# G u as three fp32r products of split operands, placed behind the first chunk of W1

### Which function is being tuned?

```python
# layer 0, per graph; w = row weights, softmax over the nodes
w = inv_scale * mask * einsum('bid,bid->bi', q, adj @ (k * mask))
x = layernorm(x + softmax(w)[:, :, None] * (x @ Wv))
# layer 1: out = Dn * H (Be * H^T (x W^T)) + b,  H = (adj != 0),  called G (x W^T) below
h = relu(G @ (x @ W1.T) + b1)
h = layer_norm(h) * gamma + beta
y = G @ (h @ W2.T) + b2 + x
x = layernorm(x + y)
```

### What was edited?

G u of the group before is computed as three fp32r products of split operands instead of one fp32 product. The high parts of u and gp are copied by ScalarE, the low parts subtracted by POOL. The product stands behind W1's chunk 0 and the transpose of w instead of ahead of chunk 0, in the same two banks as before. On VectorE the softmax maximum goes ahead of the final sum, and on POOL the product of adjacency and mask waits for low x.

```diff
+        u_hi, u_lo = sb("u_hi", [P, GR, D], F32R), sb("u_lo", [P, GR, D], F32R)
+        gp_hi, gp_lo = sb("gp_hi", [P, GR, N], F32R), sb("gp_lo", [P, GR, N], F32R)
...
+            def c2_split_product(g):
+
+                pe.wait_ge(s["gp_lo_ready"], g.n + 1)
+                pe.wait_ge(s["h_ready"], g.n * HC + HC)
+                for k in range(GR):
+                    pe.wait_ge(s["u_lo_ready"], g.n * GR + k + 1)
+                    mm = split_product(ps_c2[:, k, :], (gp_hi[:, k, :], gp_lo[:, k, :]),
+                                       (u_hi[:, k, :], u_lo[:, k, :]), True, True)
+                mm.then_inc(s["c2_done"], GR)
...
                 s_product(n, ps_s)
-                if last:
-                    pe.wait_ge(s["h_ready"], last.n * HC + HC)
-                    c2_product(last, ALL, ps_c2)
                 w1_product(g, (0,))
                 w_transpose(n)
+                if last:
+                    c2_split_product(last)
                 w1_product(g, (1,))
...
+            def u_high(g, ks):
+                part = slice(ks[0], ks[-1] + 1)
+                act.wait_ge(s["u_ready"], g.n * GR + ks[-1] + 1)
+                wait(act, s["c2_done"], g.n * GR)
+                nc.scalar.copy(u_hi[:, part], u[:, part]).then_inc(s["u_hi_ready"], len(ks))
+
+            def gp_high(g):
+                act.wait_ge(s["gp_ready"], g.n + 1)
+                wait(act, s["c2_done"], g.n * GR)
+                nc.scalar.copy(gp_hi[:], gp[:, g.par]).then_inc(s["gp_hi_ready"], 1)
...
-            def step(g, n, m, old):
+            def step(g, n, m, last, old):
                 t_copy(n)
+                if last:
+                    u_high(last, HALVES[0])
                 zt_high(g)
+                if last:
+                    u_high(last, HALVES[1])
                 if old:
                     final_norm(old)
                 hidden(g, 0)
+                if m:
+                    gp_high(g)
                 softmax_exp(n)
...
                 dots(n)
+                softmax_max(n)
                 if last:
                     final_sum(last, read=read)
-                softmax_max(n)
                 hidden_low(g, 0)
...
             def masked_adj(m):
                 pool.wait_ge(am_loaded[m.par], 16 * AM_LOADS * (m.half + 1))
                 wait(pool, s["w_ready"], m.n)
+                if m.n > 1:
+                    pool.wait_ge(s["xt_lo_ready"], m.n + 1)
...
+            def u_low(g, ks):
+                part = slice(ks[0], ks[-1] + 1)
+                pool.wait_ge(s["u_hi_ready"], g.n * GR + ks[-1] + 1)
+                wait(pool, s["c2_done"], g.n * GR)
+                Q.tensor_tensor(u_lo[:, part], u[:, part], u_hi[:, part].bitcast(F32), ALU.subtract).then_inc(
+                    s["u_lo_ready"], len(ks))
+
+            def gp_low(g):
+                pool.wait_ge(s["gp_hi_ready"], g.n + 1)
+                wait(pool, s["c2_done"], g.n * GR)
+                Q.tensor_tensor(gp_lo[:], gp[:, g.par], gp_hi[:].bitcast(F32), ALU.subtract).then_inc(
+                    s["gp_lo_ready"], 1)
...
                 if last:
                     hidden_rstd(last)
-                    pool.wait_ge(s["u_ready"], last.n * GR + GR)
+                    for ks in HALVES:
+                        u_low(last, ks)
                 r_scale(n)
                 base_rows(g)
+                if m:
+                    gp_low(g)
                 square_pair(g, 0)
```

More of the change, by code:

```diff
@@ L161, in build_program @@
             zt_hi_ready zt_lo_ready h_ready h_hi_ready h_lo_ready sq_ready q1_ready q_ready ssq_ready
-            hmu2_ready hvar_ready hve_ready rs_ready u0_ready u_ready
+            hmu2_ready hvar_ready hve_ready rs_ready u0_ready u_ready u_hi_ready u_lo_ready gp_hi_ready gp_lo_ready
             base_ready f_ready st2_ready mv2_ready ve2_ready rstd2_ready nmr2_ready y_ready y2_ready
@@ L577, in _ @@
             nc.scalar.copy(w2_hi[:, :, 0:D], w2_c[:]).then_inc(s["w2_hi_ready"], 1)
-            step(Group(0, 0), Group(0, 1), Group(0, 2), None)
-            step(Group(0, 1), Group(0, 2), Group(0, 3), None)
+            step(Group(0, 0), Group(0, 1), Group(0, 2), None, None)
+            step(Group(0, 1), Group(0, 2), Group(0, 3), Group(0, 0), None)
             for it in range(1, NG // 2 - 1):
                 for k in range(2):
-                    step(Group(it, k), Group(it, k + 1), Group(it, k + 2), Group(it - 1, k))
-            step(Group(0, NG - 2), Group(0, NG - 1), None, Group(0, NG - 4))
+                    step(Group(it, k), Group(it, k + 1), Group(it, k + 2), Group(it - 1, k + 1), Group(it - 1, k))
+            step(Group(0, NG - 2), Group(0, NG - 1), None, Group(0, NG - 3), Group(0, NG - 4))
             end = Group(0, NG - 1)
```

### Where does the old version spend its time?

How to read it: one execution, slowest core, us unless ns; L and a number is a source line. 1 busy time by engine, 2 the same in 40 slices (tenths; PEclk the granted TensorE clock), 3 DMA queues, 4 the chain that set the end, 5 groups by cost and what they waited for, 6 DMA issues and landing times. The chain is left out here.

```text
span 414.0 us, 7788 instructions
## 1 busy us (share of the span) xinstructions
PE 400.1 (97%) x2648; PEld 360.4 (87%) x2648; DVE 327.9 (79%) x1082; ACT 258.2 (62%) x457; POOL 207.7 (50%) x174
## 2 busy tenths in 40 slices
PE   8999999999999999999999999999999999999893
PEld 7788989899898989889898998889899898989681
DVE  2576778797888879788787978879797887877775
ACT  3457465666857566674866668476576747655573
POOL 0565546464654646255454636446364564744242
PEclk9999999999999999999999999999999999999998
DMA  8822406142241615025161323416132151510002
GB/s 268 284 76 43 162 3 203 53 128 88 64 181 52 203 53 167 38 75 182 52 202 52 103 106 71 182 52 203 53 105 102 63 193 51 154 51 27 23 29 102
DMA packets 19487, 44.48 MB, mean 107 GB/s; under 512 B 4340, under 2 KB 4468, under 8 KB 19444
## 3 DMA queue, kind: packets, MB, share of 16 engines
q1 hardware_dynamic: 19160, 43.20, 32.1%
q10 hardware_dynamic: 288, 0.79, 0.5%
HBM read 35.56 MB, written 8.42 MB: 106 GB/s over the span
## 5 line engine op out<-in xcount | busy, mean ns | idle before, releaser
L263 PE MATMUL ps<-w_hi,h_lo 128*128 128x258 f32 x256 | 74.0, 289 | 0.0
L263 PE MATMUL ps<-w_hi,h_hi 128*128 128x258 f32 x256 | 73.0, 285 | 0.0
L263 PE MATMUL ps<-w_lo,h_hi 128*128 128x258 f32 x256 | 72.3, 282 | 0.0
L692 DVE TENSOR_TENSOR h_lo<-h,h_hi 128x512 fp32r<-128x512 f32 x64 | 56.9, 889 | 18.8 <-ACT h_hi L498 18.5
L495 ACT ACTIVATE h<-ps,vec_cols 128x512 f32<-128x512 f32 x64 | 43.5, 680 | 34.6 <-PE ps L263 33.6
L930 POOL TENSOR_TENSOR q<-sq 128x512 f32<-128x512 f32 x31 | 44.4, 1433 | 38.6 <-ACT sq L502 38.6
L925 POOL TENSOR_TENSOR base<-x,b_half 128x1024 f32<-128x1024 f32 x16 | 38.7, 2420 | 49.6 <-DVE f L735 48.7
L263 PE MATMUL ps<-zt_hi,w_lo 128*128 128x512 f32 x128 | 55.9, 437 | 0.0
L263 PE MATMUL ps<-zt_hi,w_hi 128*128 128x512 f32 x128 | 50.9, 398 | 0.0
L263 PE MATMUL ps<-zt_lo,w_hi 128*128 128x512 f32 x128 | 50.6, 395 | 0.0
L514 ACT ACTIVATE x<-r,nmr,rstd 128x256 f32<-128x256 f32 x64 | 33.3, 591 | 26.5 <-DVE nmr L681 26.5
(11 more groups left out here) (108 smaller groups left out, 996.4 us busy)
## 6 DMA issues: line engine op xcount, KB each, us to landing
xt_in<-in_xt SPq DMA_DIRECT2D x16, 512.0 KB, 7.8
x_in<-in_x SPq DMA_DIRECT2D x16, 512.0 KB, 7.5
out_x<-y SPq DMA_DIRECT2D x15, 512.0 KB, 2.6
at_in<-in_adj_t SPq DMA_DIRECT2D x16, 256.0 KB, 5.6
a_in<-in_adj SPq DMA_DIRECT2D x16, 256.0 KB, 5.7
mask_in<-in_nodemask SPq DMA_DIRECT2D x16, 256.0 KB, 6.5
dn_rows<-dn_dram SPq DMA_DIRECT2D x16, 256.0 KB, 4.6
f<-in_w_t SPq DMA_DIRECT2D x2, 512.0 KB, 9.0
```

Source lines behind the costliest of these rows:

```text
L263: mm = nc.tensor.matmul(o, w[a], m[b], start=first and j == 0, stop=last and j == 2)
L692: V.tensor_tensor(h_lo[:, hc, :], h[:, hc, :], h_hi[:, hc, :].bitcast(F32), ALU.subtract).then_inc(s["h_lo_ready"], 1)
```

### How long did it take before?

| | |
|---|---|
| median of 3 executions | 417.88 us (416.91 to 418.67) |
| profiled execution, its own time and its span | 415.76 us, 414.0 us |
| busy share PE, PEld, DVE, ACT, POOL | 97%, 87%, 79%, 62%, 50% |
| TensorE's granted clock | 0.995 of full |
| starts of the final sum f in two steps one after the other | 200.01 and 224.02 us |
| idle time of PE by the waits, all together | under 8 us of 414.0 |

### Faster or slower?

| | before | after |
|---|---|---|
| median of 4 executions | 418.08 us (416.91 to 418.67) | 431.12 us (431.0 to 431.66) |
| profiled span | 414.0 us | 429.3 us |
| busy PE, DVE, POOL | 97%, 79%, 50% | 94%, 81%, 61% |
| most steps (distance of two starts of f) | 24.01 us | 25.32 us |

The account below looks back on a forecast made before the run. TensorE was taken to bind with VectorE 0.17 us behind; VectorE's longer loop, with TensorE's saving lost in waits, would add about 10 us over 14 steps: 428 us, 80% range 412 to 440.

Parts of the forecast that it names:

- TensorE binds but VectorE is only 0.17 us behind: Steady stretch: TensorE's matmuls run without idle time in a 24.0 us step; low x ends 0.17 us before its product starts.
- the twelve fp32r products save 0.29 us a step: G u on TensorE: 1.89 us as eight fp32 passes, about 1.60 as twelve fp32r; 4 us over 14 steps.
- f ends about 1.5 us later: G u ends behind W1's first chunk (about 1.6 us), so f ends about 1.5 us later and POOL's base waits for it.
- the first low h is thereby freed by 0.9 us: VectorE: the low part of h's first block is no longer held up, giving back 0.9 us.
- what base would hold: POOL's base, 2.4 us, falls on VectorE's second low h and holds it about 1.4 us.
- squares the third for up to 1.2: POOL: G's new low part, about 1.2 us, pushes the first squares onto the third low h, held up to 1.2 us.
- what the prediction had drawn: Second low h held about 1.4 us by POOL's base, third low h up to 1.2 us by the first squares.
- The sum: 14 steps of +0.4 to +1.5 us, most likely +0.7, so about +10 us for the kernel.
- the forecast 0.5 to 1.7: VectorE's loop from f to low x grows by net 0.5 to 1.7 us a step.
- the forecast's two at their largest: Holds of VectorE by POOL: second low h about 1.4 us, third low h up to 1.2 us.
- The likeliest +0.7: Most likely growth of each of 14 steps, in us, within a range of +0.4 to +1.5.
- The splits of u end in time: Splits of u for the moved G u were to end just in time; no cost was given.

### Why was the prediction right on the sign and short on the size?

The main cause is a hold of VectorE by POOL, not the cost of the new work. G u now ends behind W1's first chunk, f ends later against the step's first product, and POOL's base, which waits for f, starts in the middle of VectorE's chain. Base (2.74 us) holds the small softmax scaling p_row for 2.0 us, and the low part of G behind it holds the second low part of h for 0.64 us. Low x, the end of that chain, comes late, and TensorE waits 1.0 us for it in 13 steps, 13.1 us in all, where it had waited 1.6. That this is close to the loss of 13.0 us is chance: in a step the delay costs TensorE 1.6 us with what stands around the wait, and the cheaper G u gives back 0.3. With the new position, the softmax maximum ahead of f and the adjacency wait, and no splits, the kernel took 435.36 us; with base cut to one column and all splits kept it took 409.23, less than before the change. Whether the earlier softmax maximum has a part in what base meets was not measured apart from the position.

Point by point:

- That TensorE binds but VectorE is only 0.17 us behind was right, and it decided the sign: growth of the chain beyond that slack shows as a wait of the bottleneck. In two of the steps before, VectorE was behind TensorE already.
- The forecast that the twelve fp32r products save 0.29 us a step was right: 0.31 us between the same two neighbours, 0.31 us between steps with and without the splits (25.63 and 25.32), and 24.01 us a step before against 23.70 with base cut short, where TensorE binds in both. The Trainium skill, page "FP8 and Floating Point Precision", section "TensorE Precision Notes", says that true fp32 takes four passes through the array; the traces roughly agree, for a product of 256 columns costs 0.43 us in fp32 (the eight matmul rows of four products start 0.22 us apart) and 0.12 as one fp32r product, 3.6 times less.
- The forecast that f ends about 1.5 us later, and that the first low h is thereby freed by 0.9 us, was right, if slightly large: f starts 1.31 us later behind t (9.63 us in place of 8.32), and the first low h went from 1.61 to 0.68 us.
- The step that failed was what base would hold: the forecast had it hold the second low h for about 1.4 us, and squares the third for up to 1.2. Two engines' queues were laid over one another, but the small operations between two low parts of h were taken as free to pass. In fact p_row, 0.27 us before, stood first and was held for 2.0 us, nearly all of base's duration. That pushed the second low h behind base, where only the low part of G held it, for 0.64 us, and the third out of the reach of the squares, so it was not held at all. With p_row moved to ScalarE the trace showed what the prediction had drawn: the second low h 1.96 us, the third 1.72, a hold of 1.28 and one of 1.04 us.
- The sum came out short, and the missed operation is only part of the reason. From the first low h to the end of low x VectorE's chain grew by 1.69 us, the upper end of the forecast 0.5 to 1.7, because the holds came to 2.64 us in all, as much as the forecast's two at their largest; that the range still held them is partly luck, since they fell on other operations. With p_row on ScalarE, where the holds fell as drawn, a step still took 1.1 us more than before and the kernel 428.63 us. The likeliest +0.7 had room for only about 0.4 us of hold on the third low h, and 1.04 were measured there. In the changed kernel most steps grew by 1.31 us; over fourteen steps that made 14.4 us in place of 10, and not 18, because two steps of the kernel before had lasted 25.1 us already and the last distance shrank by 0.56.
- The splits of u end in time, as forecast: G u starts 0.02 us behind the transpose ahead of it, and no wait of G u for u's low part appears.
- The wait of the adjacency product for low x, which the prediction did not price, is worth much once the chain is late. With the new position and no splits the kernel took 456.77 us without that wait and 435.36 with it: the adjacency product had started just ahead of the small nmr and held it for 1.06 us, and behind TensorE's longer idle time its granted clock was 0.50 for about 3 us in such a step, 0.974 in the mean of the run in place of 0.999. In the profiled execution of the kernel before, the same hold stood in two steps and made each 1.1 us longer, so the wait gave back about 2 us that the sum did not have.

The Trainium skill, page "SBUF — State Buffer", section "Who interferes with whom", has a rule for such holds: VectorE and GpSimd share a pair of SBUF ports under an exclusive lock, the one that issues second fully blocks, and a VectorE operation takes part when it has two SBUF inputs, or is of a kind like tensor_scalar that can enter a mode using both ports. The traces agree: p_row (tensor_scalar) ended 0.08 us behind base, the low parts of h and nmr (two SBUF inputs) were held the same way, while the low parts of z, with an input in PSUM, took 1.29 us together beside POOL's low part of u (203.28 to 204.56 us), as before, and bn_stats, with one input, 1.39 us beside the squares, as before. The remark on the same page of the Trainium skill that the order of issue decides who blocks is also borne out: the first low h, issued 0.23 us ahead of base, was not held, and base took 2.74 us in place of 2.42.

### What carries over to other kernels?

Before moving a product, follow what its reader releases on the other engines: here the saving on the bottleneck was 0.31 us a step, and one POOL operation, which waits for f and so for the moved product, cost 1.6 by its new place (25.32 us a step with it, 23.70 with it cut short). When two engines can hold one another, lay their queues side by side with every operation in them, the smallest too: an operation of 0.27 us was held for 2.0 us here, and taking it away put the next in its place. Where the slack of the second engine is a tenth of a microsecond, an operation off the critical path should be told when to start, as the wait for low x does for the adjacency product: it was worth 21 us in the kernel with the new position and no splits.

### What did the runs show of the hardware that was not expected?

- A VectorE operation of 4 elements in each partition (nmr, 0.16 us alone) took 1.22 us beside a POOL product of 1.26 us that had started 0.06 us earlier. Its small size gave it no protection.
- With the position alone changed, a single idle time of TensorE of 2.10 us inside a full step was followed by a granted clock of 0.50 (the level of 1.2 GHz) for about 3 us. There six matmuls of 512 columns in a row started 0.43 us apart in place of 0.23, and the first stood 0.60 us ahead of its neighbour in place of 0.34 at full clock: about 1.4 us lost. An idle time of 1.66 us in the same trace (before 209.88 us), and the 1.05 us of the changed kernel, left the clock at 1.00.
